# Grouping a projection's matmuls by six and a head's two maxima side by side in an attention unit

**Profiler page.** How to read it: one execution, slowest core, us unless ns; L and a number is a source line. 1 busy time by engine, 2 the same in 40 slices (tenths; PEclk the granted TensorE clock), 3 DMA queues, 4 the chain that set the end, 5 groups by cost and what they waited for, 6 DMA issues and landing times. The chain is left out here.

```text
span 2947.2 us, 47508 instructions
## 1 busy us (share of the span) xinstructions
PE 2792.0 (95%) x17985; PEld 2180.3 (74%) x17985; DVE 1801.3 (61%) x2820; ACT 1294.0 (44%) x2202; POOL 1515.7 (51%) x1002
## 2 busy tenths in 40 slices
PE   7999999999999999999999942999999999999998
PEld 5677777777777777777777631888888888788887
DVE  5777777777777777777777747434435353534331
ACT  4565665565656656565655510222313222222221
POOL 3887887788788778878877732011111111111111
PEclk9999999999999999999999965999999999999999
DMA  6546555555555555556555321232323142323321
GB/s 201 148 129 168 160 144 158 166 153 151 157 162 151 162 158 154 148 152 172 143 163 142 98 98 62 50 92 70 86 57 111 31 114 57 85 58 88 87 35 18
DMA packets 147817, 349.02 MB, mean 118 GB/s; under 512 B 16496, under 2 KB 18032, under 8 KB 141488
## 3 DMA queue, kind: packets, MB, share of 16 engines
q1 hardware_dynamic: 131248, 311.93, 36.6%
q0 software_dynamic: 14336, 33.56, 6.3%
q10 hardware_dynamic: 2048, 1.05, 0.1%
HBM read 227.33 MB, written 117.70 MB: 117 GB/s over the span
## 5 line engine op out<-in xcount | busy, mean ns | idle before, releaser
L697 ACT ACTIVATE probs<-ps_exp 128x512 f32<-128x512 f32 x1024 | 609.0, 598 | 406.1 <-PE ps_exp L520 383.7
L897 DVE TENSOR_REDUCE mx<-ps_max 128x1 f32<-128x512 f32 x1024 | 668.6, 685 | 151.3 <-PE ps_max L510 145.1
L1068 POOL TENSOR_TENSOR psumk<-psumk,probs 128x1024 f32<-128x1024 f32 x256 | 613.6, 2397 | 25.7 <-ACT probs L697 1.8
L1769 POOL DMA_INDIRECT out<-y,idx_out x64 | 102.8, 1606 | 922.5 <-DVE y L1665 731.1
L1068 POOL TENSOR_TENSOR psumk<-probs 128x1024 f32<-128x1024 f32 x128 | 304.9, 2382 | 320.5 <-PE ps_av L548 297.9
L520 PEld LDWEIGHTS ps_exp<-qs,ks 100*128 100x128 f32 x2048 | 369.7, 190 | 116.8 <-issue 31.5
L520 PE MATMUL ps_exp<-qs,ks 100*128 100x256 f32 x2048 | 432.1, 294 | 12.8 <-ACT probs L697 8.1
L510 PE MATMUL ps_max<-ks,qs 98*128 98x512 f32 x1024 | 397.8, 409 | 9.6 <-DVE mx L897 2.5
L1523 PE MATMUL ps_h<-exT_hi,ew_hi 128*128 128x512 f32 x1024 | 402.8, 393 | 1.5 <-DVE exT_lo L1641 1.5
L1523 PE MATMUL ps_h<-exT_lo,ew_hi 128*128 128x512 f32 x1024 | 400.2, 391 | 0.0
L1523 PE MATMUL ps_h<-exT_hi,ew_lo 128*128 128x512 f32 x1024 | 399.8, 390 | 0.0
(11 more groups left out here) (214 smaller groups left out, 4913.4 us busy)
## 6 DMA issues: line engine op xcount, KB each, us to landing
qs<-q_parts SPq DMA_DIRECT2D x192, 256.0 KB, 4.8
ks<-k_parts SPq DMA_DIRECT2D x192, 256.0 KB, 6.8
w_stage<-in_weights SPq DMA_DIRECT2D x48, 1024.0 KB, 5.0
tok<-in_x SPq DMA_DIRECT2D x32, 1024.0 KB, 6.8
k_parts<-k_st SPq DMA_DIRECT2D x62, 512.0 KB, 2.9
q_parts<-q_st SPq DMA_DIRECT2D x62, 512.0 KB, 8.1
out<-tok SPq DMA_DIRECT2D x64, 256.0 KB, 4.1
normed<-tok SPq DMA_DIRECT2D x16, 1024.0 KB, 4.4
```

The source lines that it names most:

```text
L697: nc.scalar.activation(probs[:, kt, h, :], ps_exp[:, h, :], ACT.Exp, scale=SCALE).then_inc(exp_done, 1)
L897: nc.vector.tensor_reduce(out=mx[:, qt, pair:pair + 1], in_=ps_max[:, qt, :], axis=AX_X, op=ALU.max).then_inc(max_done, 1)
L1068: nc.gpsimd.tensor_tensor(out=psumk[:, :, :], in0=probs[:, 0] if step == 0 else psumk[:, :, :], in1=probs[:, step + 1], op=ALU.add).then_i ...
L1769: pool.indirect_dma_start(out=out, out_offset=bass.IndirectOffsetOnAxis(ap=idx_out[:, i:i + 1], axis=0), in_=y[:, i % HTT, :], in_offset=N ...
```

**Old kernel.**

| | before |
|---|---|
| time, median of 3 runs | 2950.89 us (2950.45 to 2951.38) |
| profiled execution | 2949.02 us, span 2947.2 us |
| TensorE busy | 2792.0 us, 95% |
| VectorE busy | 1801.3 us, 61% |
| ScalarE busy | 1294.0 us, 44% |
| GpSimd busy | 1515.7 us, 51% |
| TensorE busy from 800 to 1200 us (attention) | 397.21 of 400 us, granted clock 1.00 |
| VectorE, ScalarE, GpSimd busy there | 301.04, 242.19, 321.70 us |

**Computes.**

```python
# attention: x, ctx are (16, 512, 512)
qh = split_heads(layernorm(x) @ wq.T + bq)
kh, vh = split_heads(ctx @ wk.T + bk), split_heads(ctx @ wv.T + bv)
scores = einsum('bhqd,bhkd->bhqk', qh, kh) / sqrt(32)
scores = where(mask == 0, -1e9, scores)
out = einsum('bhqk,bhkd->bhqd', softmax(scores), vh)
x = x + merge_heads(out) @ wo.T + bo
# experts: each of 8 takes its top 1024 tokens of layernorm(x)
h = silu(xg @ W1.T) * (xg @ W3.T)
x = x + scatter_add(h @ W2.T * token_w)
```

**Modification.** The calls of one unit on TensorE are put in another order; what each call does, and the other engines' programs, stay as they were. Pieces 0 and 1, and 2 and 3, of projection "a" now follow each other, as do pieces 0 and 1 of "b"; the two maxima of each head follow each other; and the third piece of "b" moves ahead of `maxima`, which then stands directly ahead of the products with V.

```diff
                     scores_exp(unit, u, 0, 0)
                     fill("a", 0)
+                    fill("a", 1)
                     scores_exp(unit, u, 0, 1)
                     half_max(1, 0)
-                    fill("a", 1)
                     half_max(1, 1)
                     fill_small("as")
                     scores_exp(unit, u, 1, 0)
+                    fill("a", 2)
+                    fill("a", 3)
                     half_max(2, 0)
-                    fill("a", 2)
                     half_max(2, 1)
                     scores_exp(unit, u, 1, 1)
-                    fill("a", 3)
+                    fill("b", 0)
+                    fill("b", 1)
                     half_max(3, 0)
+                    half_max(3, 1)
                     scores_exp(unit, u, 2, 0)
-                    half_max(3, 1)
-                    fill("b", 0)
+                    fill("b", 2)
                     scores_exp(unit, u, 2, 1)
-                    fill("b", 1)
                     if has_next:
                         maxima(unit + 1)
-                    fill("b", 2)
                     if has_prev:
                         probs_v(unit - 1, (u - 1) % UNITS, b - 1 if u == 0 else b, KT - 1)
                         sums(unit - 1, (u - 1) % UNITS)
```

**Forecast.** TensorE, busy almost without a break, was taken to set the attention stage's time; 0.23 us of added wait less 0.15 saved gave 0.08 us a unit, about 10 us over 128 units: 2960 us, range 2934 to 2986.

**Outcome.** About level: a run takes 0.37% more time than it did.

The changed kernel takes 2961.92 us (median of 7 runs, 2961.58 to 2964.23) against 2951.38 us for the kernel before in the same comparison: ratio 1.0037, 95% interval 1.0025 to 1.0048. It is 10.5 us slower. The profiled execution has a span of 2959.9 us against 2947.2 us.

The account below looks back on a forecast made before the run.

Parts of the forecast that it names:

- the sum behind it: Per unit on TensorE: 0.23 us added wait less 0.15 us removed pauses, 0.08 us, times 128 units, about 10 us slower.
- "I add nothing": Split of the maxima and its DMA start later, about 1 us less for next unit; no time added, range widened upward.
- The wait ahead of the transposes of the maxima: TensorE, each unit: last head's reductions end later against the transposes, which wait 0.23 us.
- The pause of 0.08 us at the third head's maxima: TensorE, each unit: 0.32 us in place of 0.24 after the third pair's first maximum; the 0.08 us goes.
- the strongest way to the other side: Where VectorE is late, pauses of 0.25 us and more go: 0.15 us net a unit, about 2932 us; faster 0.31.
- The pause of 0.07 us behind the transposes: TensorE, each unit: return to the projection behind the transposes, 0.31 us in place of 0.24, goes, saving 0.07 us.

**Why the time was right and the reason wrong.**

The forecast was 2960 us, 2934 to 2986, slower by 10 us; the kernel takes 2961.92 us. That the figure was hit is luck: the sum behind it spreads 0.08 us over each of the 128 units, and that is not what happens.

**The main cause.** The loss is in the main one wait a batch, in 14 of the 16 batches: TensorE idles 0.57 us, and its work goes on 0.63 us later, 8.8 of the 10.5 us. At the end of the fifth unit TensorE transposes the first tile of the second layernorm, the one ahead of the experts, and in the new order ScalarE delivers that tile too late. With the old order put back in that unit alone, and the new one kept in the other seven, the kernel took 2951.4 us, ratio 1.0005 with an interval of 0.9996 to 1.0014. With the new order in that unit alone it took 2960.78 us, 1.0026 to 1.0053. In the traces the stretch from the fifth unit's transposes of the maxima to the sixth's grew from 12.91 to 13.62 us, and all others together shrank by 0.06 us a batch. The remaining 1.7 us are not divided; the interval of the 10.5 us itself runs from 7.4 to 14.2.

**The step that failed: "I add nothing" for what starts later.** The prediction saw that the split of the maxima and its DMAs would start later against the next unit, looked only at the next unit's scores as the one who might wait, and put that into the range. The next unit's scores did not wait noticeably more for those DMAs (4.7 us in the whole stage before, 4.5 after; their weight loads 17.5 and 18.3). The one who waited was a job that uses neither the maxima nor their rows: it merely stands behind them in two other engines' programs, the layernorm's moments behind the last reductions on VectorE and the tile behind the split, a copy and two DMA issues on ScalarE. In the kernel before the tile was done 0.35 us before TensorE reached its transposes; in the changed kernel, where they wait for it, they start 0.15 us after it, so about 0.2 us were to spare. The change made the tile 0.82 us later against the products with V, behind which its transposes stand (it starts 1.08 instead of 0.26 us after the last group of them), and 0.82 less 0.2 is the 0.6 us that are lost. Of the 0.82 us, 0.70 come from the third piece of projection "b", which no longer stands between the transposes of the maxima and the products. When the moments were put ahead of the last reductions on VectorE, and the tile ahead of the copy and the issues on ScalarE, with TensorE's new order kept, the wait went and the time fell to 2955.91 us. It did not fall all the way, since the moments then delayed the last head's reductions, and TensorE waited another 0.20 us for those in the fifth unit.

**The wait ahead of the transposes of the maxima: right in kind, too large.** Forecast were 0.23 us a unit, in which TensorE waits for the last head's reductions; the changed trace shows 0.37 us from the scores to the transposes in place of 0.24, a loss of 0.13 us. The sum had put 0.16 us between the end of a reduction and the matmul that it releases; the transposes start 0.06 us after the reductions. The trace of the kernel before had this too: the maximum that waits starts at 1013.82, 0.08 us after its reduction's end at 1013.74, but the prediction had taken the start of the matmul behind it, less a step.

**The pause of 0.08 us at the third head's maxima: right in its unit, but not the same in each.** It is gone; the matmuls behind a pair of maxima follow at the ordinary step. But it was read from one unit and counted in 128. In the kernel before the pauses around the maxima come to 0.03 us in three of a batch's eight units and to 0.48 in the second, where VectorE came late. That unit gains 0.36 us net, which is what the prediction had named as the strongest way to the other side; it is one unit in eight.

**The pause of 0.07 us behind the transposes: wrong.** It was counted as saved, but 0.31 us now pass between the transposes and the products with V, where 0.14 us passed between the transposes and a projection. With only the third piece moved ahead of the transposes, which then wait for nothing, the 0.31 us are there too, and the kernel took 2953.36 us, not the 2942 us that a saving of 0.07 us in 128 units would give. Piece, transposes and the step to the products take 0.99 us in the new order and took 1.01 in the old one, so the switch is paid wherever it stands.

**The sum.** The forecast 0.08 us a unit in 128 units is in truth about nothing over the other seven units, where the wait for the last maxima and the pauses saved cancel, and a wait that the sum did not hold in 14 units of 128. What remains unsplit by a run is whether in the changed kernel VectorE's and GpSimd's chain alone would also have made the tile late. It ended 0.08 us ahead of ScalarE's, and a tile started right at its end would, by the times of the trace, still have held TensorE up for about 0.5 us (1055.77 plus 0.8 for the tile and 0.15 to its transposes, against 1056.25 without a wait); that is an estimate, and no run moved this chain alone. That ScalarE's queue alone is enough was seen with the third piece moved alone: a wait of 0.44 us while the scale and shift had been ready 0.9 us.

**What to carry to other kernels.**

When a call moves later on the engine that sets the time, follow not only who uses its result but everything that stands behind its consumers in their own queues, down to the next place where the first engine waits for one of them; a job without any data in common can lie there with a few tenths of a microsecond to spare. Cut a repeating schedule into its periods and compare them one by one: a difference of 0.4% that looks spread over 128 units can be one wait in one unit of eight. And a forecast that hits the time has not shown its reason: an experiment that restores one period does.

**What the runs showed of the hardware.**

From the float32 transposes to the products with V, which use 32 columns at a time, 0.31 us pass whether TensorE waited before the transposes or not, against 0.14 us from the same transposes to a full projection, which then needs 0.31 us to its own second matmul. From a projection's last matmul to those products it was 0.33 us (1019.03 to 1019.36 in the kernel before). I had taken the pause for one that belongs to the return to the projection; what in the switch takes the time, these runs do not tell.

A DMA issue holds ScalarE's queue for 0.58 us: the copy of k starts at 1055.22, 0.05 us after the issue from 1054.59 has ended, though VectorE had written its input by 1054.50 (0.72 us from 1053.78). A piece of work that has already started runs on: the second issue, from 1055.24, lies beside the copy, so the two add about 0.6 us to the chain to the tile and not twice that. The Trainium skill, Perfetto Trace Analysis, section "What 'DMA-bound' means", says that such a slice on the issuing engine's track is the making of descriptors and not the movement of data. The trace agrees as far as it goes: ScalarE goes on to the copy as soon as the slice ends; what the 0.58 us are spent on, no run here shows.
